# A recommender tower on one core: both tiles' gram products placed side by side, layer 2 behind them

### Which function is being tuned?

```python
e = jnp.stack([tbl_0[ids[:, 0]], ..., tbl_26[ids[:, 26]]], axis=1)   # (2048, 27, 128)
interactions = jnp.einsum('bnd,bmd->bnm', e, e)
i, j = jnp.triu_indices(27, k=1)
z = interactions[:, i, j]                                            # (2048, 351)
h = jnp.concatenate([z, dense_ctx], axis=1)                          # (2048, 367)
h = jnp.maximum(h @ W_top1 + b_top1, 0.0)                            # 512
h = jnp.maximum(h @ W_top2 + b_top2, 0.0)                            # 256
y = h @ W_top3                                                       # 1
```

### Which lines change?

In the pairs between the first and the last, layer 2 of the pair before moves from between the two tiles' gram products to behind both, and the turned banks of tile 1 come two by two behind the second and the fourth chunk of layer 1. ScalarE takes the banks in the new order, and three of GpSimd's hold-back points follow: gathers 4 and 5 of tile 1 start at half of tile 1's gram, 6 to 9 at its end, 10 to 13 behind layer 2. The order in the last pair stays.

```diff
@@ gpsimd, keep_back @@
                     elif (t, f) == (1, 4):
+                        pool.wait_ge(gram_full, grams + TILE_GRAMS + TILE_GRAMS // 2)
+                    elif (t, f) == (1, 6):
+                        pool.wait_ge(gram_full, grams + PAIR_GRAMS)
+                    elif (t, f) == (1, 10):
                         pool.wait_ge(mlp_full, chunk + M1 + TILES)
-                    elif (t, f) == (1, 6):
-                        pool.wait_ge(gram_full, grams + TILE_GRAMS + TILE_GRAMS // 2)
-                    elif (t, f) == (1, 10):
-                        pool.wait_ge(gram_full, grams + PAIR_GRAMS)
@@ tensor @@
                     for m in range(M1):
                         layer1(p - 1, m)
+                        if p < LAST:
+                            if m % 2 == 1:
+                                turn(p, 1, m - 1)
+                                turn(p, 1, m)
+                            continue
                         turn(p, 1, m)
...
                 if p < LAST:
                     gram_products(p, 0)
-                if 0 < p < LAST:
+                gram_products(p, 1)
+                if p > 0:
                     layer2(p - 1)
-                gram_products(p, 1)
-            layer2(LAST - 1)
@@ scalar @@
                         take_layer1(chunk, m)
+                        if p < LAST:
+                            if m % 2 == 1:
+                                take_turned(p, 1, m - 1)
+                                take_turned(p, 1, m)
+                            continue
                         take_turned(p, 1, m)
```

### What did one profiled run look like?

One profiled execution on the slowest core, in us unless ns is written; L12 is line 12 of the kernel. 1 busy time (PEld: TensorE's weight loads), 2 busy tenths in 40 slices (PEclk: granted clock), 3 DMA queues, 4 the chain that ended last, 5 costly groups with the idle time before them and its releaser, 6 DMA issues.

```text
span 485.5 us, 8200 instructions
## 1 busy us (share of the span) xinstructions
PE 399.8 (82%) x3484; PEld 321.7 (66%) x3484; DVE 222.9 (46%) x158; ACT 177.2 (36%) x304; POOL 243.1 (50%) x263
## 2 busy tenths in 40 slices
PE   5975487759978898689978898589978898688997
PEld 2643376648766676567766676567766677567986
DVE  5694175508931295018931295018931296014110
ACT  5352174323341442315241442315242352314642
POOL 6667436440563656545563656545562657545000
PEclk9988559969996999689996999689996999688999
DMA  7933276115310365145710354145611364135050
GB/s 184 198 98 94 78 199 125 55 39 140 118 42 24 67 159 120 39 52 135 160 44 28 67 160 120 36 52 130 168 43 28 56 144 91 34 44 128 23 90 17
DMA packets 53981, 44.06 MB, mean 91 GB/s; under 512 B 39810, under 2 KB 43983, under 8 KB 53945
## 3 DMA queue, kind: packets, MB, share of 16 engines
q1 hardware_dynamic: 43993, 26.52, 24.0%
q0 software_dynamic: 8192, 16.79, 14.6%
q10 hardware_dynamic: 1760, 0.22, 0.3%
HBM read 36.43 MB, written 7.09 MB: 90 GB/s over the span
## 4 chain that ended last, share of the span: by engine, by line
PE 76%; issue 10%; another core or an unknown queue 6%; ACT 5%; DVE 2%; DMA 1%; SPq 0%; DVEq 0%; ACTq 0%
PE emb_ps L549 19%; PE emb_ps L551 18%; PE gram_ps L577 15%; PE mlp_ps L603 8%; PE mlp_ps L594 6%; PE emb_ps L560 5%; PE mlp_ps L648 2%; ACT emb L815 2%; ACT gram L826 1%; ACT h L835 1%; DMA gram<-tbl_rows 1%; DVE onehot L715 1%; PE emb_ps L621 1%; DVE table_lo L731 1%
## 5 line engine op out<-in xcount | busy, mean ns | idle before, releaser
L523 POOL DMA_INDIRECT rows<-tbl_rows,idx x256 | 242.3, 946 | 202.7 <-issue 63.7
L715 DVE TENSOR_TENSOR onehot<-ids_b,row_id 125x2048 fp32r<-125x2048 int32 x72 | 159.4, 2284 | 79.6 <-PE emb_ps L551 56.3
L549 PE MATMUL emb_ps<-onehot,table_hi 125*128 125x512 f32 (+1 forms) x400 | 158.6, 402 | 20.8 <-ACT emb L815 11.2
L551 PE MATMUL emb_ps<-onehot,table_lo 125*128 125x512 f32 (+1 forms) x400 | 151.9, 385 | 0.6 <-issue 0.4
L577 PE MATMUL gram_ps<-emb 128*54 128x54 f32 x2048 | 89.0, 231 | 51.8 <-issue 46.3
L577 PEld LDWEIGHTS gram_ps<-emb 128*54 128x54 f32 x2048 | 73.8, 142 | 68.4 <-issue 61.0
L549 PEld LDWEIGHTS emb_ps<-onehot,table_hi 125*128 125x128 f32 x400 | 82.2, 205 | 45.1 <-ACT emb L815 13.5
L551 PEld LDWEIGHTS emb_ps<-onehot,table_lo 125*128 125x128 f32 x400 | 82.6, 206 | 12.7 <-issue 2.1
L826 ACT COPY gram<-gram_ps 118x432 f32<-118x432 f32 x64 | 33.4, 521 | 142.1 <-remote 93.6
L747 DVE TENSOR_TENSOR mlp_ps<-mlp_ps,rows 128x256 f32<-128x256 f32 x14 | 6.1, 433 | 138.2 <-PE mlp_ps L603 138.2
L715 DVE TENSOR_TENSOR onehot<-z,mlp_ps 125x2048 fp32r<-125x2048 int32 x16 | 36.3, 2285 | 30.0 <-PE mlp_ps L648 15.1
(11 more groups left out here) (42 smaller groups left out, 102.2 us busy)
## 6 DMA issues: line engine op xcount, KB each, us to landing
ids_b<-ids_onehot SPq DMA_DIRECT2D x33, 256.0 KB
products<-gram SPq DMA_DIRECT2D x28, 216.0 KB
gram<-tbl_rows SPq DMA_DIRECT2D x9, 480.0 KB
rows<-tbl_rows,idx POOLq DMA_INDIRECT x256
z<-products SPq DMA_DIRECT2D x14, 126.0 KB
h<-tbl_rows SPq DMA_DIRECT2D x2, 480.0 KB
z<-products SPq DMA_DIRECT2D x7, 112.0 KB
w_sb<-w SPq DMA_DIRECT2D x1, 768.0 KB
```

The lines of the kernel that those rows point to most:

```text
L523: pool.indirect_dma_start(out=rows[:, t, f, :], out_offset=None, in_=gathered_tables[f], in_offset=bass.IndirectOffsetOnAxis(ap=idx[:, p, ...
L549: nc.tensor.matmul(ps[:, 0:width], table_hi[0:ROWS, k, j, :], columns[:, c, :], start=j == 0, stop=False)
L551: last = nc.tensor.matmul(ps[:, 0:width], table_lo[0:ROWS, k, j, :], columns[:, c, :], start=False, stop=j == ROWS_PER - 1)
L715: nc.vector.tensor_tensor(onehot[0:ROWS, seq % ONEHOT_RING, :].rearrange("p (j b) -> p j b", b=width), *operands, ALU.is_equal).then_inc(o ...
```

### How long did it take before?

| | before |
|---|---|
| median of 3 runs | 482.06 us (479.14 to 483.51) |
| profiled execution, its time / its span | 487.3 us / 485.5 us |
| mean granted TensorE clock in it | 0.888 |
| TensorE matmuls busy | 399.8 us (82%) |
| GpSimd / VectorE / ScalarE busy | 243.1 / 222.9 / 177.2 us |
| chain that ended last, TensorE's share | 76%; issue 10% |
| gram products, line 577 | 89.0 us busy, 51.8 us idle before them, 46.3 of it "issue" |
| layer 2, line 603 | 37.3 us busy |

### Faster or slower?

The edit cost 2.3% of the run time.

| | before | after |
|---|---|---|
| median | 483.7 us (479.1 to 487.1, 10 runs) | 496.2 us (489.4 to 503.3, 10 runs) |
| ratio after / before | | 1.0228, 95% interval 1.0168 to 1.0289 |
| profiled execution, its time / its span | 487.3 us / 485.5 us | 502.8 us / 501.0 us |
| mean granted clock in it | 0.888 | 0.857 |
| layer 2 (line 603), busy | 37.3 us | 26.0 us |

The kernel became slower by 2.3%, which is 11 us; the medians differ by 12.5 us.

The account below looks back on a forecast made before the run. TensorE was taken to set the pace, held around the change by the gram products: tile 1 plus 2.5 us, layer 2 minus 1.6, so plus 0.9 a pair, 5.4 over six; 482.1 + 5.4 = 487.5 us, range 474 to 499.

Parts of the forecast that it names:

- Tile 1 starts at the low clock and takes 8.8 us instead of 6.3: Gram products: tile 1, right behind tile 0's gaps, starts at the low clock with gathers under it, plus 2.5 us.
- the gaps that the prediction carried over from tile 0: Tile 0's gram products in pair 2: gaps of 0.4 to 1.0 us that no wait explains, coming while gathers run.
- Layer 2 at the full clock, 3.9 us instead of 5.5: Layer 2, now behind both tiles: part of it, perhaps all, runs at the full clock, minus 1.6 us.
- The sum of both, plus 0.9 us a pair: Gram products and layer 2: tile 1's plus 2.5 and layer 2's minus 1.6 us, plus 5.4 over six pairs.
- The way to the other side: Low clock hides the gaps: tile 1 7 us, layer 2 3.5, minus 1.3 a pair, 474 us; no separate chance given.
- Scores, stores and one-hots have slack: Work beside TensorE's gram products and layer 2: has time to spare; no time was added for it.
- The turned banks in twos remove no wait: Layer 1: chunks and turns already follow each other without a gap, so the new order of banks saves nothing.
- About as many gathers run under tile 1 as now: Tile 1's gram products: two gathers from under layer 2 run there, two more come at its half.

### Why was the prediction right in sign and wrong in its reason?

The main cause of the measured 2.3% is that ten gathers now run without a break while the lookups start. Before, the gathers paused after four, right at the start of the lookups. In the run of ten, TensorE's signals reach VectorE and ScalarE some 6 us late (pair 2), VectorE stops making one-hots for 4.4 to 7.1 us a pair, and TensorE waits for one-hots and for PSUM banks and goes on at the lower clock. The lookups take 167.4 us in the six changed pairs instead of 133.3. Three runs show it: the kernel before with only the gathers joined in that way took 510.7 us; the new order with the last six of the ten gathers held until later lookups took 485.1 us, like the kernel before; the new order with the ten gathers replaced by plain copies took 461.0 us.

- **"Tile 1 starts at the low clock and takes 8.8 us instead of 6.3": missed.** The low clock was there, but only until about 150.8 us, and tile 1 got shorter. ScalarE takes the last bank of tile 0 at 150.57 and layer 2 starts at 155.35, so tile 1 takes about 4.9 us. 110 of the short instructions went through in one stretch across the two tiles, and the clock came back in it (0.70 as the mean of 147.84 to 152.80). Of the gaps that the prediction carried over from tile 0 two were left in tile 1, 0.37 us each.
- **"Layer 2 at the full clock, 3.9 us instead of 5.5": right.** It took 3.72 us in pair 2, and 26.0 us instead of 37.3 over the whole kernel. The Trainium skill, "TensorE: Matmul & The Clock Gate", Part 1, states that the clock has a half and a full rate, set by how busy TensorE has been; the trace agrees, with 0.50 (1.2 GHz) behind the gaps and again behind the 4.41 us wait in the lookups, and 1.00 (2.4 GHz) behind the long stretch.
- **The sum of both, plus 0.9 us a pair, had the wrong sign.** Measured: minus 3.0 us a pair (145.4 to 127.4 in six). The way to the other side that the prediction named, minus 1.3 us a pair, was even too small.
- **"Scores, stores and one-hots have slack": this is the step that failed.** It took the work beside TensorE's gram products to have time to spare and put the growth of the lookups at nothing, gave no row for it, and didn't ask when the signal between TensorE and VectorE arrives. The lookups grew by 5.7 us a pair (34.1 in six), and that alone turned a gain of 18 us into a loss.
- **"The turned banks in twos remove no wait": right.** Alone they gave 482.8 us, a ratio of 0.9995 (0.9957 to 1.0033).
- **"About as many gathers run under tile 1 as now" was near (three started under it, four before) and beside the point.** The gathers that left tile 1 and layer 2 had to go somewhere, and where they went wasn't priced. In the trace of before ScalarE took the last gram bank at 166.24, after 3.2 us of standing idle, with TensorE already in the lookups since 162.67. TensorE's last gram product had ended at 162.75: the late signal stood in the trace before the change.

So the 487.5 us came out on the right side of 482 by luck, from two errors that partly cancel: tile 1 too long by some 4 us a pair, the lookups too short by 5.7.

What stays open: how the gathers delay the signals. No run separates the indexing, the time that GpSimd is at work and the scattered reads, nor gives the share that the products' stores have. With the stores held back, VectorE's waits for signals were about 11 us shorter and 25 us of other waits came in. In pair 2 of the kernel before, a delay from 162.75 to 166.24 us ended before the stores were issued at 166.79, so it comes without them too. The number of gathers in a row doesn't set the delay by itself. In pair 2 of the kernel before, ScalarE took a lookup at 171.47, right behind TensorE's last product for it (end 171.43), while six gathers ran from 166.48 to 173.7. In that kernel's last changed pair VectorE waited 3.06 us behind six.

### What carries over to other kernels?

When work is reordered, follow what is released by it on the other engines, above all gathers that were paced by the old order: the same gathers at another point made a difference of 25 us in the old order (485.4 to 510.7) and of 34 us in the new one (485.1 to 519.4). Count the slack between two engines with the signal's arrival as the trace has it, by the start of the engine that waits less the end of the one it waits for, and not by the two engines' durations. In pair 2 the new order had TensorE's clock back at 1.00 from 151 us on, ahead of layer 2; in the old one it was still 0.50 from 153 to 154 us, within layer 2. That is what these two orders did here, and not shown as a rule.

### What did the runs show of the hardware?

- Beside a run of indexed gathers, issued by GpSimd every 1.25 us, signals of TensorE arrived some 6 us late (164.99 to 171.14). Beside plain copies with the same bytes and packets they did not, and the kernel took 461.0 us against 496.2.
- The late signals came through when the gathers paused. Before the change ScalarE, VectorE and GpSimd took up work at 166.24, 166.41 and 166.48, the gather having ended at 165.10 and TensorE's product at 162.75.
- The delay mostly shows in the profile as a wait for "remote": so named are VectorE's longest waits in five of the six changed pairs, and in the other (3.40 us) it is put down to TensorE.
- GpSimd issues a plain copy of 64 KB every 0.54 us (eight in 4.32 us), an indexed gather of 64 KB every 1.25 us.
- A wait of 4.41 us in the lookups is followed by the low clock: the next product takes 0.79 us instead of 0.48, and the mean granted clock is 0.50 from 173 to 176 us.
